# Column sums moved into 32-column tiles of TensorE, and attention's value product in two 64-column tiles

### What is the reference?

```python
scores = einsum('bhqd,bhkd->bhqk', q, k) / sqrt(d) + causal
tmp_attn = softmax(scores, axis=-1)
tmp_sum = sum(tmp_attn, axis=-2)                 # column sums
_, topk_idx = top_k(tmp_sum, heavy_budget)
mask = heavy_mask | band                         # chosen or recent keys
probs = softmax(where(mask, scores, neg), axis=-1)
attn = einsum('bhqk,bhkd->bhqd', probs, v)       # value product
```

### What does the change do?

In the column sums `tot`, the ones and VectorE's multiply-adds are gone. For each query tile TensorE multiplies the reciprocal row sums, as weights of one column, by the exponentials. Chunk j of 512 keys goes to the 32-column tile j of the array and adds up over the 16 tiles in partition 32j of one PSUM bank. These products are issued two tiles behind the scores. Wide and narrow tiles alternate, so that two score slots of 2048 and 1536 columns and the new bank fit in PSUM. The scaling of the maxima moves from ScalarE to VectorE, and the row leaves in four copies and four stores. In attention the value product of up to 512 queries becomes two of up to 256 on the two 64-column halves of the array; the reciprocal and the scaling are split alike.

```diff
-    order = list(range(NT - 1, -1, -1))
+    WIDE = (NC - 1) * TOK
+    large = [q for q in range(NT - 1, -1, -1) if (q + 1) * P > WIDE]
+    small = [q for q in range(NT - 1, -1, -1) if (q + 1) * P <= WIDE]
+    order = [q for pair in zip(large, small) for q in pair] + small[len(large):]
...
-        sc = m.ps("sc", [P, 2, T])
+        sc = m.ps("sc", [P, T + WIDE])
+        sum_ps = m.ps("sum", [P, TOK])
...
+                    def scores(n, q):
+                        pe.wait_ge(expd, h * NT + max(n - 1, 0))
...
+                    def totals(n, q):
+
+                        pe.wait_ge(inverted, h * NT + n + 1)
+                        if n == 0:
+                            pe.wait_ge(row_done, h * NC)
+                        for c, w in chunks_of(q):
+                            j = c // TOK
+                            mm = pe.matmul(sum_ps[32 * j:32 * j + 1, 0:w], rinv[:, n % 3:n % 3 + 1], e[:, n % 3, c:c + w],
+                                           start=(n == 0), stop=(n == finals[j]), skip_group_check=True)
+                        mm.then_inc(summed, 1)
                     for n, q in enumerate(order):
+                        scores(n, q)
                         if n >= 2:
+                            totals(n - 2, order[n - 2])
...
-                    for c in range(NC):
-                        mm = pe.matmul(sc[0:1, 0, c * TOK:(c + 1) * TOK], ones[:, :], tot[:, c * TOK:(c + 1) * TOK], start=True, stop=True)
...
-                        act.activation(nb[:, n % 2:n % 2 + 1], mx[:, n % 2:n % 2 + 1], ACT.Copy, scale=SCALE).then_inc(biased, 1)
...
+                        dve.wait_ge(maxed, g + 1)
+                        dve.tensor_scalar(nb[:, n % 2:n % 2 + 1], mx[:, n % 2:n % 2 + 1], SCALE, None, ALU.mult).then_inc(biased, 1)
...
-                            dve.scalar_tensor_tensor(tot[:, 0:w], e[:, n % 2, 0:w], rinv[:, n % 2:n % 2 + 1], tot[:, 0:w],
-                                                     ALU.mult, ALU.add).then_inc(totalled, 1)
...
-                        pe.matmul(ot[:, g % 2, lo:TOK], v[:, u, kt, :], e[:, x % RINGS, lo:TOK],
-                                  start=(kt == 0), stop=(x == last_of[g])).then_inc(summed, 1)
+                            pe.wait_ge(scaled, 2 * (h * NG + max(g - 1, 0)))
+                        for j in range(2):
+                            a, b = max(lo, j * HALF), (j + 1) * HALF
+                            if a < b:
+                                mm = pe.matmul(ot[2 * DH * j:2 * DH * (j + 1), g % 2, a - j * HALF:HALF], v[:, u, kt, :], e[:, x % RINGS, a:b],
+                                               start=(kt == 0), stop=(kt == G * g + (j + 1) * G // 2 - 1))
+                        mm.then_inc(summed, 1)
...
-                        dve.reciprocal(inv[:, g % 2, :], ot[DH:2 * DH, g % 2, :]).then_inc(inverted, 1)
+                        for j in range(2):
+                            dve.reciprocal(inv[:, g % 2, j * HALF:(j + 1) * HALF], ot[2 * DH * j + DH:2 * DH * (j + 1), g % 2, 0:HALF]).then_inc(inverted, 1)
```

More of the change, by code:

```diff
@@ L1867, in column_sum_phase @@
     SCALE = float(DH) ** -0.5
-    order = list(range(NT - 1, -1, -1))
+    WIDE = (NC - 1) * TOK
+    large = [q for q in range(NT - 1, -1, -1) if (q + 1) * P > WIDE]
+    small = [q for q in range(NT - 1, -1, -1) if (q + 1) * P <= WIDE]
+    order = [q for pair in zip(large, small) for q in pair] + small[len(large):]
+    finals = {c: max(n for n, q in enumerate(order) if (q + 1) * P > c * TOK) for c in range(NC)}
     with ExitStack() as ctx:
@@ L1873, in column_sum_phase @@
         cmf = m.sb("cmf", [P, 2, P])
-        e = m.sb("e", [P, 2, T])
+        e = m.sb("e", [P, 3, T])
         mx = m.sb("mx", [P, 2])
         nb = m.sb("nb", [P, 2])
[L1877 to L1881, removed]
-        sc = m.ps("sc", [P, 2, T])
+        rsum = m.sb("rsum", [P, 3])
+        rinv = m.sb("rinv", [P, 3])
+        row = m.sb("row", [P, TOK])
+        sc = m.ps("sc", [P, T + WIDE])
+        sum_ps = m.ps("sum", [P, TOK])
         cm_in = m.sem("cm_in")
@@ L1890, in column_sum_phase @@
         inverted = m.sem("inverted")
-        totalled = m.sem("totalled")
         summed = m.sem("summed")
@@ L1895, in column_sum_phase, with slot @@
         block = ctx.enter_context(nc.Block())
-        TILES = NT
+        def slot(n, a, b):
+            return sc[:, (n % 2) * T + a:(n % 2) * T + b]
         @block.sync
@@ L1905, in load, with store @@
                 load_stacks(sp, qk[:, u], qk_dram, h, DH, qk_in[u])
+            def store(h):
+                sp.wait_ge(row_done, (h + 1) * NC)
+                for c in range(NC):
+                    sp.dma_start(sums[bass.ds(h, 1), c * TOK:(c + 1) * TOK], row[32 * c:32 * c + 1, :]).then_inc(row_stored, 16)
             load(0, 0)
@@ L1909, in turn @@
                 for u in range(2):
-                    sp.wait_ge(summed, i * 2 + u + 1)
+                    sp.wait_ge(summed, (i * 2 + u + 1) * NT)
                     load(i * 2 + u + 2, u)
-                    sp.wait_ge(row_done, i * 2 + u + 1)
-                    sp.dma_start(sums[bass.ds(i * 2 + u, 1), :], row[:, :]).then_inc(row_stored, 16)
+                    store(i * 2 + u)
             run_turns(sp, NH // 2 - 1, turn)
             for u in range(2):
-                sp.wait_ge(row_done, NH - 1 + u)
-                sp.dma_start(sums[NH - 2 + u:NH - 1 + u, :], row[:, :]).then_inc(row_stored, 16)
-            sp.wait_ge(row_stored, 16 * NH)
+                store(NH - 2 + u)
+            sp.wait_ge(row_stored, 16 * NC * NH)
         @block.tensor
         def _(pe):
-            pe.wait_ge(init, 3)
+            pe.wait_ge(init, 2)
             def turn(i):
@@ L1927, in turn @@
                     pe.wait_ge(qk_in[u], (i + 1) * 96)
+                    def scores(n, q):
+                        pe.wait_ge(expd, h * NT + max(n - 1, 0))
+                        for c, w in chunks_of(q):
+                            pe.matmul(slot(n, c, c + w), qk[:, u, 0, q * P:(q + 1) * P], qk[:, u, 1, c:c + w],
+                                      start=True, stop=(c + w < (q + 1) * P))
+                        pe.matmul(slot(n, q * P, (q + 1) * P), cm[:, 0, :], cm[:, 1, :], start=False, stop=True).then_inc(scored, 1)
@@ L1928, in turn @@
                     for n, q in enumerate(order):
-                        g = h * TILES + n
+                        scores(n, q)
                         if n >= 2:
[L1932 to L1943, removed]
-                    for c in range(NC):
-                        mm = pe.matmul(sc[0:1, 0, c * TOK:(c + 1) * TOK], ones[:, :], tot[:, c * TOK:(c + 1) * TOK], start=True, stop=True)
-                    mm.then_inc(summed, 1)
+                            totals(n - 2, order[n - 2])
@@ L1947, in _ @@
+                    totals(NT - 2, order[NT - 2])
+                    totals(NT - 1, order[NT - 1])
             run_turns(pe, NH // 2, turn)
@@ L1954, in turn @@
                     for n, q in enumerate(order):
-                        g = h * TILES + n
-                        act.wait_ge(maxed, g + 1)
-                        act.wait_ge(expd, h * TILES + max(n - 1, 0))
-                        act.activation(nb[:, n % 2:n % 2 + 1], mx[:, n % 2:n % 2 + 1], ACT.Copy, scale=SCALE).then_inc(biased, 1)
+                        g = h * NT + n
                         act.wait_ge(biased, g + 1)
[L1960 to L1965, removed]
+                        act.wait_ge(summed, h * NT + max(n - 2, 0))
+                        act.wait_ge(inverted, h * NT + max(n - 2, 0))
+                        act.activation(e[:, n % 3, 0:(q + 1) * P], slot(n, 0, (q + 1) * P), ACT.Exp,
+                                       bias=nb[:, n % 2:n % 2 + 1], scale=SCALE, accum_out=rsum[:, n % 3:n % 3 + 1]).then_inc(expd, 1)
+                    act.wait_ge(summed, (h + 1) * NT)
+                    act.wait_ge(row_stored, h * 16 * NC)
+                    for c in range(NC):
+                        act.activation(row[32 * c:32 * c + 1, :], sum_ps[32 * c:32 * c + 1, :], ACT.Copy).then_inc(row_done, 1)
             run_turns(act, NH // 2, turn)
@@ L1969, in _ @@
         def _(dve):
-            dve.memset(ones[:, :], 1.0).then_inc(init, 1)
             dve.wait_ge(cm_in, 32)
@@ L1978, in peak, with invert @@
                     def peak(n, q):
-                        g = h * TILES + n
+                        g = h * NT + n
                         dve.wait_ge(scored, g + 1)
-                        dve.tensor_reduce(mx[:, n % 2:n % 2 + 1], sc[:, n % 2, 0:(q + 1) * P], AX.X, ALU.max,
+                        dve.wait_ge(expd, h * NT + max(n - 1, 0))
+                        dve.tensor_reduce(mx[:, n % 2:n % 2 + 1], slot(n, 0, (q + 1) * P), AX.X, ALU.max,
                                           negate=True).then_inc(maxed, 1)
[L1984 to L1994, removed]
-                            dve.scalar_tensor_tensor(tot[:, 0:w], e[:, n % 2, 0:w], rinv[:, n % 2:n % 2 + 1], tot[:, 0:w],
```

(30 more changed lines are left out.)

### What did one profiled run look like?

One profiled execution on the slowest core, in us unless ns is written; L12 is line 12 of the kernel. 1 busy time (PEld: TensorE's weight loads), 2 busy tenths in 40 slices (PEclk: granted clock), 3 DMA queues, 4 the chain that ended last, 5 costly groups with the idle time before them and its releaser, 6 DMA issues. The chain is left out here.

```text
span 8576.0 us, 84049 instructions
## 1 busy us (share of the span) xinstructions
PE 6556.2 (76%) x26502; PEld 4452.5 (52%) x26502; DVE 4972.7 (58%) x8482; ACT 2404.3 (28%) x4766; POOL 736.0 (9%) x360
## 2 busy tenths in 40 slices
PE   2888857777777777767979959645429889998899
PEld 1666645555555555554547844322218722222587
DVE  2888856666666666665663222687887733333322
ACT  1222222222222222224432111344412133333111
POOL 0555500000000000001101101000000000000011
PEclk6999956666666666668989979656655588887899
DMA  4333332322222122212120031111102221111200
GB/s 153 119 137 133 133 90 55 84 55 55 62 77 59 54 62 79 55 34 101 47 71 30 22 113 74 55 30 32 27 18 60 50 45 30 30 39 43 82 26 27
DMA packets 554973, 545.85 MB, mean 64 GB/s; under 512 B 69072, under 2 KB 473296, under 8 KB 529616
## 3 DMA queue, kind: packets, MB, share of 16 engines
q1 hardware_dynamic: 554624, 541.59, 21.4%
HBM read 380.16 MB, written 161.35 MB: 63 GB/s over the span
## 5 line engine op out<-in xcount | busy, mean ns | idle before, releaser
L297 PE MATMUL proj_acc<-proj_xn,proj_w 128*128 128x512 f32 x3072 | 728.4, 400 | 126.3 <-ACT proj_decay L343 91.1
L2313 PE MATMUL attend_ot<-attend_e,attend_v 128*64 128x512 f32 (+3 forms) x1280 | 687.7, 628 | 91.4 <-ACT attend_e L2340 91.4
L297 PEld LDWEIGHTS proj_acc<-proj_xn,proj_w 128*128 128x128 f32 x3072 | 594.0, 194 | 260.8 <-ACT proj_decay L343 94.1
L1937 PE MATMUL csum_sc<-csum_qk 96*128 96x512 f32 (+3 forms) x640 | 289.2, 568 | 395.6 <-ACT csum_e L1961 349.9
L390 DVE SCALAR_TENSOR_TENSOR proj_y<-proj_raw,proj_cw,proj_y 128x2048 f32<-128x2048 f32 x144 | 575.5, 3996 | 19.1 <-DVE proj_y L386 3.0
L1610 DVE TENSOR_TENSOR scan_part<-scan_y_ps,scan_before 128x64 f32<-128x64 f32 x512 | 114.6, 224 | 792.5 <-PE scan_y_ps L1305 494.4
L1370 ACT ACTIVATE scan_zt<-scan_zt_ps 64x128 f32<-64x128 f32 (+2 forms) x448 | 129.1, 288 | 1490.7 <-PE scan_zt_ps L1255 1050.7
L1305 PE MATMUL scan_y_ps<-scan_ring,scan_ST 128*128 128x64 f32 x2048 | 449.8, 420 | 66.3 <-ACT scan_ST L1370 42.8
L1305 PEld LDWEIGHTS scan_y_ps<-scan_ring,scan_ST 128*128 128x128 f32 x2048 | 438.5, 330 | 84.4 <-ACT scan_ST L1370 43.5
L885 POOL TENSOR_TENSOR ffn_hid_low<-ffn_hid,ffn_hid_high 128x512 fp32r<-128x512 f32 x128 | 164.6, 1286 | 3574.5 <-ACT ffn_hid_high L875 3574.5
L938 DVE TENSOR_TENSOR ffn_hid<-ffn_gate,ffn_l 128x512 f32<-128x512 f32 x128 | 88.0, 688 | 582.7 <-PE ffn_l L821 351.8
(11 more groups left out here) (260 smaller groups left out, 13467.6 us busy)
## 6 DMA issues: line engine op xcount, KB each, us to landing
scan_abar<-decays SPq DMA_DIRECT2D x256, 256.0 KB, 4.2
csum_qk<-qk SPq DMA_DIRECT2D x96, 256.0 KB
cmax_qk<-qk SPq DMA_DIRECT2D x96, 256.0 KB
attend_qk<-qk SPq DMA_DIRECT2D x96, 256.0 KB
proj_beta_rows<-beta SPq DMA_DIRECT2D x16, 1024.0 KB, 8.1
stream_k<-proj_res SPq DMA_DIRECT2D x16, 1024.0 KB, 3.9
stream_beta_k<-proj_resb SPq DMA_DIRECT2D x16, 1024.0 KB, 3.9
stream_beta_v<-proj_resb SPq DMA_DIRECT2D x16, 1024.0 KB, 3.8
```

What stands on the lines that cost most here:

```text
L297: mm = pe.matmul(acc[:, (j * TT + t) % 8, :], w[:, u, wh, j, k, :], xn[:, xh, k, t * TOK:(t + 1) * TOK], start=(p == 0 and k == 0), stop=( ...
L1937: pe.matmul(sc[:, n % 2, c:c + w], qk[:, u, 0, q * P:(q + 1) * P], qk[:, u, 1, c:c + w], start=True, stop=(c + w < (q + 1) * P))
L2313: pe.matmul(ot[:, g % 2, lo:TOK], v[:, u, kt, :], e[:, x % RINGS, lo:TOK], start=(kt == 0), stop=(x == last_of[g])).then_inc(summed, 1)
```

### How fast was the old version?

| | |
|---|---|
| median of three runs | 8566.85 us (8565.0 to 8574.71) |
| the profiled execution | 8577.77 us, span 8576.0 us |
| TensorE busy | 6556.2 us, 76% |
| VectorE busy | 4972.7 us, 58% |
| ScalarE busy | 2404.3 us, 28% |
| column sums: first and last score product | 5435.7 and 6247.6 us |
| attention: first and last value product | 6871.2 and 7908.1 us |

### What was expected?

The prediction took VectorE (busy 371 of 465 us) to hold up the column sums and TensorE (468 of 512 us) to bound attention. 8567 - 118 (column sums) - 90 (attention) gave about 8360 us, range 8170 to 8530.

### Did it help?

New time over old: 0.9892, so faster.

The changed kernel takes 8475.56 us (median of four runs, 8471.39 to 8477.33), the kernel before 8565.92: a ratio of 0.9892, 95% interval 0.9875 to 0.9909. That is faster by 90 us, or 1.1%, where 207 were forecast. The profiled execution took 8477.33 us.

What follows compares the result with a forecast made beforehand.

Steps and rivals of the forecast that it cites:

- attention's term: Attention: value products split in two tiles, 28 of a head's 40 a quarter cheaper; some 90 us saved in all.
- the clock of 0.84: Attention's profiled clock before the change; the prediction priced attention's saving at it and supposed the column sums might draw one like it.
- the clock could spoil the sum: Column sums: clock stays near its present level, a head costs 68 us, kernel near 8740 us; slower given 0.12.
- The counting of overlapped products: Column sums: n products count as n+1 instruction times; a head's weighted sums about 48 such times, 24 us or 46.
- the 44 forecast: Column sums: a head takes about 44 us if the denser stream draws a clock like attention's 0.84, against 51.4 before.
- VectorE's multiply-adds left the path: Column sums: multiply-adds, about as much as the maxima's 20.5 us per head, go; VectorE and ScalarE keep under 30 us.
- The denser stream on TensorE: Column sums: TensorE's added products might raise the clock from a mean of 0.59 to one like attention's 0.84.
- 118 us forecast for the column sums: Column sums: 7.4 us saved on each of 16 heads, some 118 us in all.

### Why was the prediction wrong?

**The main cause.** Letting the two half products of attention's value product overlap left TensorE at 1.2 GHz: its granted clock in that stage fell from 0.85 to 0.52, and the stage rose from 1044 to 1180 us. Those 136 us were taken from the 246 us that the column sums gave (823 to 577 us). With the column sums changed alone the kernel took 8335 us, with both changes 8476, with neither 8563.

**The step that failed** was attention's term. The prediction took a quarter off each full product, "7.5 us a head, about 9 at this clock", and forecast 90 us saved. It kept the clock of 0.84 as if it were a property of the stage, while the same step let the products run side by side and so changed what TensorE does there. It saw that the clock could spoil the sum, but looked for it only in the column sums, where the load rose. The overlap itself was worth more than the quarter: at the low clock the value product of a full unit takes 1.05 us in place of 1.90. But the undivided product took 1.01 us at the high clock, so against that the whole gain is gone. The scores pay on top: a score instruction of 512 columns went from 0.49 to 0.80 us, and a full unit (a key tile with all 512 queries) from 1.43 to 1.78 us.

**What shows that it is the overlap.** With the two halves put on the same 64 columns, everything else alike, the clock was 0.92, a full unit 1.44 us, the stage 992 us and the kernel 8284 us. So neither the doubled number of instructions and weight loads nor VectorE's split work is the cause. With a useless fp32 product of up to 256 columns added to every unit of the changed kernel, the clock was 0.83, the stage 1083 us and the kernel 8381 us: more work, and 95 us less than the changed kernel. There the useless product runs beside the second half and the first half runs alone, so that the value work of a unit again takes 1.90 us at the low clock, as undivided. So two tiles at work side by side don't hold the clock down by themselves; the column sums, with up to four tiles overlapped, ran at 0.90 too. The Trainium skill, TensorE: Matmul & The Clock Gate, Part 1, says that the clock is gated by how busy the engine has recently been. The pair with and without the useless product agrees, 0.83 and 0.52; but the busy share of the profile is not that measure, since with a second score product in every unit TensorE showed as busy for 1349 of 1412 us at 0.52.

**The counting of overlapped products was wrong too, the other way.** The prediction counted n neighbouring products as n+1 instruction times, from four short products in the scan that took 1.12 us. That row already spoke against it: the four lie in two 64-column tiles and took about as long as two full-width products of that length (1.05 us), so a pair cost about one. In the column sums eight instructions in four tiles took 1.03 us, and so did six in three and four in two: n products cost one product, that is two instruction times, where the prediction charged up to five. The Trainium skill, TensorEngine Tiling (Array Packing), Key Properties, states that different tiles can load weights and multiply in parallel, and the trace agrees. Together with a clock of 0.90, where 0.84 was assumed, this makes a head 36 us (577 / 16) in place of the 44 forecast.

**What was right.** VectorE's multiply-adds left the path: its busy time in the column sums fell from 660 to 397 us. The denser stream on TensorE drew the high clock there; that it did so because it is denser is read from the two profiles (0.60 and 0.90) and was not tried by itself. The old attention behind the new column sums took 1046 us, so the two parts don't disturb each other.

**The sum.** 118 us forecast for the column sums were 246, and 90 forecast for the attention were minus 136. The column sums gave 128 us more than forecast and attention 226 less, so the first error covered more than half of the second. That the direction came out right, and the time within the stated range, is luck. 246 less 136 is 110; the other stages were together some 10 us longer, and the profiled times differ by 100 us where the medians differ by 90.

**What stays open.** Where the boundary lies: a second score product in each unit left the clock at 0.52 and cost 232 us of stage time (1180 to 1412), while the useless fp32 product, which also took the halves apart, raised it. No run tells what it is in these loads that counts.

### What carries over to other kernels?

In this stage, which TensorE bounds, the clock belonged to what the engine was given to do. Before such work is shortened, look at the granted clock of that stage, and price the new version at both levels, with the instructions that the change does not touch. Overlapping products in column tiles paid in the column sums (823 to 577 us), where TensorE had been waiting for another engine and the change gave it more to do. The busy share did not tell the clock: TensorE was busy for nine tenths of the attention at 0.85 and at 0.52.

### What did the runs show of the hardware that was not expected?

- Four column tiles of one-column weights, each streaming 512 fp32 columns, ran in the time of one: 1.03 us for eight, six or four instructions.
- A product overtook an earlier one. With the useless product on the columns of the first half, the second half, issued last, started 0.02 us behind the useless one, and the first half ran after both.
- In the changed attention the clock rose 13 times, each time within 1.5 us of the end of eight value instructions in a row, the last four without a partner; otherwise it stayed at 1.2 GHz.
- Useless work made a stage shorter: 1180 us without and 1083 us with 640 more fp32 products, at clocks of 0.52 and 0.83.
- Two products of 256 columns in place of one of 512, with no overlap, shortened the attention from 1044 to 992 us, with 1.44 us for a full unit (1.43 before) and a clock of 0.92 in place of 0.85. In the heads looked at, the clock was high again within 3.9 us of the first product after the pause between heads (7318.60 to 7322.51 us), where before it was still low after 12 us (7521.37 to 7533.73 us, a score instruction of 0.80 us). Why it stays high for more of the time was not tried.
